# The raw weights w1 and w2 exchange buffers, and the tables of the first pass are sent for two at a time

### What does this kernel compute?

```python
e = stack([tbl_t[ids[:, t]] for t in range(26)], axis=1)        # 26 tables, rows of 128
combined = concatenate([dense[:, None, :], e], axis=1)          # 2048 x 27 x 128
inter = einsum('bfd,bgd->bfg', combined, combined)
z = concatenate([dense, inter[:, iu, ju]], axis=1)              # 351 pairs of each sample
h = concatenate([z, dense], axis=1)                             # 607 values
h = maximum(h @ W1 + b1, 0)                                     # 512
h = maximum(h @ W2 + b2, 0)                                     # 256
y = h @ W3
```

### What does the change do?

It does two things. SP waits, ahead of each table u from 2 on, until both DMAs of table u-2 have landed. And w1 and w2 exchange places: w2 goes into the `gram` buffer and is sent for as soon as lo of T9 is made, without waiting for the gathers; w1 goes into the `pairs` buffer, which is made larger, and is sent for when it was before. ACT splits w2 first and then takes the first two gram blocks, splits w1, and takes the other two. DVE makes lo of w2 ahead of the one-hots of step 1, and sets the constant columns of `pairs` behind lo of w1; ACT's wait for these columns moves from ahead of the loop into it. Nothing is computed differently, and the number of instructions and bytes is the same.

```diff
+                if u >= 2:
+                    sp.wait_ge(table_ready[u - 2], 2 * 16)
                 load_table(u)
...
             spread_ids(1, 0)
+            sp.wait_ge(lo_made, ONE)
+            sp.dma_start(w2_raw, w2.rearrange("(k p) n -> p k n", p=P)).then_inc(w2_ready, 16)
             for g in range(NG):
                 sp.wait_ge(gathered[1][g], 16 * GROUP)
-            sp.wait_ge(lo_made, ONE)
             sp.dma_start(w1_raw, w1[D:D + 3 * P, :].rearrange("(k p) n -> p k n", p=P)).then_inc(w1_ready, 16)
...
-            sp.dma_start(w2_raw, w2.rearrange("(k p) n -> p k n", p=P)).then_inc(w2_ready, 16)
...
ACT
+            act.wait_ge(w2_ready, 16)
+            act.activation(w2_sb[0][:, :, :], w2_raw, ACT.Copy).then_inc(w_hi_made, 1)
+
+            act.wait_ge(w_lo_made, 1)
+            for u in range(2):
+                take_gram(0, 0, u)
             act.wait_ge(w1_ready, 16)
             act.activation(w1_sb[0][:, 0:3, :], w1_raw, ACT.Copy).then_inc(w_hi_made, 1)
-
-            act.wait_ge(w_lo_made, 1)
-            for i in range(2):
-                for u in range(2):
-                    take_gram(0, i, u)
+            for u in range(2):
+                take_gram(0, 1, u)
             act.wait_ge(w1_summed, 1)
             act.activation(w1_sb[0][:, 3, :], w1_dense, ACT.Copy).then_inc(w_hi_made, 1)
-            act.wait_ge(w2_ready, 16)
-            act.activation(w2_sb[0][:, :, :], w2_raw, ACT.Copy).then_inc(w_hi_made, 1)
-            act.wait_ge(columns_made, 2)
...
                 take_slots(b, 0, 1)
+                act.wait_ge(columns_made, 2)
                 take_turn(b - 1, 0)
DVE
             dve.wait_ge(w_hi_made, 1)
-            dve.tensor_tensor(w1_sb[1][:, 0:3, :], w1_raw, w1_sb[0][:, 0:3, :].bitcast(f32), ALU.subtract)\
+            dve.tensor_tensor(w2_sb[1][:, :, :], w2_raw, w2_sb[0][:, :, :].bitcast(f32), ALU.subtract)\
                .then_inc(w_lo_made, 1)
             make_table(1, 0)
             make_table(1, 1)
...
             dve.tensor_tensor(w1_dense, w1_dense, w1_twice[:, :], ALU.add).then_inc(w1_summed, 1)
             dve.wait_ge(w_hi_made, 2)
+            dve.tensor_tensor(w1_sb[1][:, 0:3, :], w1_raw, w1_sb[0][:, 0:3, :].bitcast(f32), ALU.subtract)\
+               .then_inc(w_lo_made, 1)
+            dve.wait_ge(w_lo_made, 2)
+            dve.memset(pairs[:, :, FILLED:FILLED + 1], 1.0).then_inc(columns_made, 1)
+            dve.memset(pairs[:, :, FILLED + 1:COLUMNS], 0.0).then_inc(columns_made, 1)
+            dve.wait_ge(columns_made, 2)
+            dve.wait_ge(w_hi_made, 3)
             dve.wait_ge(w1_summed, 1)
             dve.tensor_tensor(w1_sb[1][:, 3, :], w1_dense, w1_sb[0][:, 3, :].bitcast(f32), ALU.subtract)\
                .then_inc(w_lo_made, 1)
...
```

More of the change, by code:

```diff
@@ L118, in build @@
         gram = sb("gram", [P, SIDE, 2, QUADS])
-        pairs_home = sb("pairs", [P, max(SHARE * COLUMNS, max(CHUNKS) * D)])
+        pairs_home = sb("pairs", [P, max(SHARE * COLUMNS, max(CHUNKS) * D, 3 * H1)])
         pairs = pairs_home[:, 0:SHARE * COLUMNS].rearrange("l (j c) -> l j c", j=SHARE)
@@ L140, in build @@
         w1_dense = h2[:, :, :].rearrange("p a n -> p (a n)")
-        w1_raw = gram_row[:, 0:3 * H1].rearrange("p (k n) -> p k n", k=3)
-        w2_raw = pairs_row[:, 0:N1 * H2].rearrange("p (k n) -> p k n", k=N1)
+        w1_raw = pairs_row[:, 0:3 * H1].rearrange("p (k n) -> p k n", k=3)
+        w2_raw = gram_row[:, 0:N1 * H2].rearrange("p (k n) -> p k n", k=N1)
         whole = CHUNKS[0] * D
@@ L610, in _ @@
                .then_inc(w_lo_made, 1)
[L611 to L617, removed]
             dve.wait_ge(vectors_ready, 2 * 16)
```

### What did one profiled run look like?

The page is one execution under the profiler, slowest core; times in us unless marked ns, Lnnn a source line. Parts: engine busy times, 40 slices in busy tenths (PEclk is TensorE's granted clock), DMA queues, the critical chain, the costliest instruction groups (busy, mean ns, idle before and its releaser), DMA issues.

```text
span 379.7 us, 15229 instructions
## 1 busy us (share of the span) xinstructions
PE 340.2 (90%) x6472; PEld 325.0 (86%) x6472; DVE 243.6 (64%) x308; ACT 147.4 (39%) x305; POOL 248.6 (65%) x265
## 2 busy tenths in 40 slices
PE   0078676999999999999999999999999999999996
PEld 0077565999889997999989998999989998999996
DVE  3559766797547926597357936597357926696133
ACT  2246543543334314533335224533334315523431
POOL 6737778777777777777777776677767776770000
PEclk9999998999999999999999999999999999999999
DMA  7985729543232424233233432333232332110000
GB/s 167 244 196 158 173 71 288 160 111 103 57 96 78 111 77 92 76 89 96 64 98 79 104 87 67 82 94 87 71 86 76 111 80 60 49 48 7 0 2 1
DMA packets 20607, 36.05 MB, mean 95 GB/s; under 512 B 7698, under 2 KB 9490, under 8 KB 20596
## 3 DMA queue, kind: packets, MB, share of 16 engines
q1 hardware_dynamic: 12260, 18.84, 18.3%
q0 software_dynamic: 8192, 16.79, 17.5%
q10 hardware_dynamic: 144, 0.26, 0.6%
HBM read 35.87 MB, written 0.01 MB: 94 GB/s over the span
## 4 chain that ended last, share of the span: by engine, by line
PE 83%; DMA 6%; DVE 4%; issue 3%; SPq 1%; ACT 1%; POOL 1%; DVEq 0%; POOLq 0%
PE oh_ps L672 39%; PE work_ps L698 14%; PE work_ps L745 11%; PE tr_ps L683 6%; PE work_ps L787 5%; PE work_ps L710 3%; DMA emb_t<-table 3%; DVE onehot L526 2%; DVE lo L539 1%; PE work_ps L727 1%; DMA gram<-w 1%; DMA pairs<-table 1%; SPq L240 1%; POOL emb L315 1%; DMA emb<-table,ids_sb 1%
## 5 line engine op out<-in xcount | busy, mean ns | idle before, releaser
L315 POOL DMA_INDIRECT emb<-table,ids_sb x256 | 247.7, 968 | 92.1 <-issue 77.8
L526 DVE TENSOR_TENSOR onehot<-ids_b,rows_ps 125x1024 fp32r<-125x1024 int32 (+1 forms) x160 | 189.9, 1240 | 35.2 <-PE oh_ps L672 29.6
L672 PE MATMUL oh_ps<-onehot,hi 125*128 125x256 f32 x656 | 166.2, 292 | 28.9 <-issue 21.2
L672 PE MATMUL oh_ps<-onehot,lo 125*128 125x256 f32 x656 | 161.1, 284 | 0.0
L672 PEld LDWEIGHTS oh_ps<-onehot,hi 125*128 125x128 f32 x656 | 126.0, 192 | 32.6 <-issue 22.6
L672 PEld LDWEIGHTS oh_ps<-onehot,lo 125*128 125x128 f32 x656 | 126.4, 193 | 0.0
L377 ACT ACTIVATE emb_t<-oh_ps 128x256 f32<-128x256 f32 x80 | 51.2, 643 | 107.7 <-PE oh_ps L672 106.0
L698 PE MATMUL work_ps<-emb_t 128*32 128x26 f32 x4096 | 55.8, 196 | 7.5 <-ACT gram L398 3.5
L698 PEld LDWEIGHTS work_ps<-emb_t 128*32 128x32 f32 x4096 | 47.2, 110 | 16.4 <-issue 9.1
L566 DVE SCALAR_TENSOR_TENSOR top_in<-work_ps,top_in 128x512 fp32r<-128x512 f32 x14 | 9.6, 688 | 56.1 <-ACT top_in L420 56.1
L393 ACT ACTIVATE emb_t<-tr_ps 128x512 f32<-128x512 f32 x64 | 43.3, 748 | 0.0
(11 more groups left out here) (108 smaller groups left out, 237.7 us busy)
## 6 DMA issues: line engine op xcount, KB each, us to landing
ids_b<-ids_t SPq DMA_DIRECT2D x39, 256.0 KB
emb<-table,ids_sb POOLq DMA_INDIRECT x256, 2.5
emb_t<-table SPq DMA_DIRECT2D x3, 448.0 KB
dense_sb<-dense_t SPq DMA_DIRECT2D x8, 128.0 KB
emb<-table SPq DMA_DIRECT2D x2, 448.0 KB
gram<-table SPq DMA_DIRECT2D x2, 448.0 KB
pairs<-table SPq DMA_DIRECT2D x2, 448.0 KB
gram<-w SPq DMA_DIRECT2D x1, 768.0 KB
```

The lines of the kernel that those rows point to most:

```text
L315: pool.indirect_dma_start(emb[:, i, s, :], None, tables[t], bass.IndirectOffsetOnAxis(ap=ids_sb[:, i, t:t + 1], axis=0),).then_inc(gathere ...
L526: dve.tensor_tensor(onehot[:, n % ONEHOT_BUFFERS, 0:h, :], ids_b[0:CHUNK_ROWS, u, :].unsqueeze(1).to_broadcast([CHUNK_ROWS, h, PAIR]), row ...
L672: mm = pe.matmul(oh_ps[u % 2][:, 0, :], part[:, CHUNK_BASE[u] + chunk, :], onehot[:, (HALVES * u + s) % ONEHOT_BUFFERS, c, :], start=chunk ...
```

### How long did it take before?

| | |
|---|---|
| median of 3 runs | 379.1 us (377.99, 379.1, 379.31) |
| the profiled execution's own time | 381.57 us |
| its span | 379.7 us |
| busy: PE, PEld, POOL, DVE, ACT | 340.2, 325.0, 248.6, 243.6, 147.4 us |
| chain that ended last | PE 83%, DMA 6%, DVE 4%, issue 3% |
| DMA, mean over the span | 95 GB/s |

### What did the forecast say?

The first 76 us were taken as bound by PE's code-fetching branches and by POOL's gather stream, level with PE at 75.6 us. Gains 3.2 and 0.6 less 1.2 gave 2.6 us: 379.1 to 376.5, range 373.3 to 380.3.

### What happened to the run time?

New time over old: 0.9947, so faster.

The changed kernel takes **377.72 us** (median of 5 runs, 376.47 to 378.27) against 379.1 (5 runs beside them, 377.99 to 379.46): ratio 0.9947, 95% interval 0.9923 to 0.9972, so 1.1 to 2.9 us less; the two medians alone are 1.4 us apart (0.9964). Forecast were 376.5 and 2.6 us, with 373.3 to 380.3 as the range. The two profiled spans differ by more than the medians, 379.7 against 376.1: a profile is one execution, and that of before took 381.57 us, more than any of the five above.

What follows compares the result with a forecast made beforehand.

Steps and rivals of the forecast that it cites:

- What holds PE at the start: In turn 0, PE's long branches over gram blocks fetch code through DMA engines; last took 8.56 us, first unit at 21.22.
- Rival A: Start: code fetch waits as before, DMA share staying near 1 with two tables in flight; gain there 0, 379.7 us, 27%.
- Its size: Start: third branch taken as 5.4 us, gain 3.2, bounds 0 to 5.1; PE's first unit at 18.0.
- the second stays 7.15: Start: PE's second branch, asked for at 5.0 with T0, T1 and ids queued, keeps 7.15 us, to 12.2.
- POOL's 17th gather shift with it ... and would start at 26: Second half-step: lo of T3 and T4 and this gather, at 29.18 before, shift with PE's earlier first unit.
- 5.4 us of long gathers: POOL's 17th to 48th gathers: 31 regular steps take 38.4 us; 5.4 more go where a gather takes longer.
- The weights: Third gram block: w2 sent early removes PE's 3.46 us pause save 0.1, but PE then waits for the 48th gather.
- The gathers' own gain: POOL's gathers around the weights: DVE operations cost them 2.5 us before, 1.8 in the new order; gain 0.6.
- The clock: Second four transposes, turn 1: a 3.3 us pause brings half clock over 2.75 us; loss 1.2, bounds 0 and 1.5.
- my reading that 2.68 us do not bring the clock down: PE pauses before the change: half clock came after 3.46 us, not after 2.68; the new pause was nearer the former.
- That PE and POOL are level: At 75.6 us, PE's transposes meet the 48th gather, so a PE that comes earlier waits there.
- The sum: At the level point: 3.2 from the start plus 0.6 from the gathers, less 1.2 for the clock: 2.6 us.

Runs made afterwards that it cites:

- Run 3: Kernel before, with the four gram blocks behind one If instead of four, without the waits or the w1/w2 exchange: ratio 1.0014 against the kernel before.
- run 5: The changed kernel once more, for a second profile and new times: ratio 0.9924 against the kernel before.
- run 2: Changed kernel without SP's waits between tables, so only the exchange of w1 and w2: ratio 0.9966 against the kernel before.
- run 7: Changed kernel with one table in flight, each sent for when the one just ahead has landed: ratio 1.0029 against the kernel before.
- run 8: Changed kernel with three tables in flight, each sent for when the one three places ahead has landed: ratio 0.9982 against the kernel before.
- run 1: Kernel before plus only SP's waits between the tables, w1 and w2 as before: ratio 0.9946 against the kernel before.
- run 4: Changed kernel with tables' low parts made by subtracting row numbers in PSUM, one input in SBUF, values not the reference's: span 374.7 in one timed execution.
- run 6: Changed kernel, with ACT copying raw T0 to T8 into PSUM, where DVE's subtraction reads them: ratio 0.9938 against the kernel before.
- run 9: Changed kernel, with POOL beginning the second half-step at lo of T3, waiting for lo of T4 before the third group: 0.9889 against the kernel before.
- run 10: Changed kernel with POOL's second half-step begun at lo of T3, and raw T5 to T8 copied through PSUM: ratio 0.9849 against the kernel before.

### Why was the prediction right, and where not?

**What holds PE at the start** was right. Run 3 makes one long branch of three and PE starts at 13.3, where lo of T1 releases it; the table of depths shows the fetch's packet starting later the more is queued. Rival A is refuted: depth matters. It leaned on the rule that an engine takes its queues in turn, a packet at a time (the Trainium skill, "DMA: Bandwidth & Descriptors", Queues, rings and completion order). By that rule alone the depth of another queue would not matter to the fetch, and here its packet waited 1.2 to 5.7 us; the measurement decides.

**Its size** was right within its scatter: 5.4 us taken for the third branch; 3.9 once and 5.9 to 6.3 six times measured. The first unit was put at 18.0 and came at 15.4 in the profile after and at 18.5 in the second. The step "the second stays 7.15" was near: 6.1 to 7.2.

**The step that failed is "POOL's 17th gather shift with it ... and would start at 26"**, with 5.4 us of long gathers counted behind it and none before. I had seen what makes a gather long and counted it for the weights only. With the tables sooner, DVE's subtractions fall among the first 16 gathers, which now lose 4.6 and 1.2 us in the two profiles of the changed kernel (0.5 before). How much depends on phases: run 3 started soonest, at 13.3, and lost 3.4. In the first profile it pushed the 16th to 25.09, and then PE stood 5.88 us for its landing. So a start 5.8 sooner gave the 17th gather only 1.95 (27.23), and one 2.7 sooner gave 2.6 (run 5, at 26.60). That the gather was 5.7 us from issue to landing, with T7 sent 1.05 us behind it, I did not test apart.

**The weights.** Right that the pause of 3.46 us is hidden behind the gathers: alone, the exchange moves it to the transposes (run 2). The gathers' own gain, 0.6 in the sum (its own terms, 2.5 - 1.8, give 0.7), was 1.0 to 1.7 in five profiles with the new order (long gathers from the 33rd to the 48th lost 2.5 us before, 0.8 to 1.5 in the changed kernel and runs 2, 5, 7 and 8); the kernel that only has the waits still lost 2.2. That term was too small.

**The clock.** The pause at the level point was put at 3.3 us and the loss at 1.2. It was 0.28 in one profile, with no drop there (the 5.88 and 2.35 us had been waited in the first pass), and 1.93 in the other, with half clock from 72.4 for 3.4 us. What that cost can be read: from the second four transposes at the level point to the end of the span it is 303.6 to 304.2 us before, after, and in runs 1, 2, 4, 6, 8, 9 and 10, and 304.65 in run 5, so 0.4 to 1.1. The term was too large. That the drop can follow a wait for the 48th gather was right. But my reading that 2.68 us do not bring the clock down was not a bound, and the length of the one pause does not decide: half clock came behind 1.93 (run 5), 2.35 (the first profile), 2.57 (run 2) and 2.73 (run 1), and full clock stayed behind 2.20 (run 8, at 75.68), 2.23 (run 5, at 46.38) and 2.68 (before).

**That PE and POOL are level** is right for the kernel before and explains why neither part is worth its pause. The waits are worth 0.5% alone, the exchange 0.3%, both together 0.5 to 0.8%; the intervals are too wide to say whether the parts add. I expected the waits alone to lose their gain to the gram pause; it was 2.04 us there and left 1.1 to 3.0.

**The sum** was 2.6; measured were 1.4 by the medians and 1.1 to 2.9 by the interval, and 2.0 to 3.8 in the second set. In the profiles the level point came 3.3 and 4.0 us sooner, where the 48th gather was to gain 3.8, and the clock cost nothing and 0.4 to 1.1, so the spans are 3.6 and 3.4 shorter, both above 2.6. The first gathers were left out, the weights' term was too small and the clock's too large; that these errors went against each other is luck. The executions timed in the first set gained less than the profiles, and no trace shows which term is smaller there.

### What carries over to other kernels?

A branch over a large block of code is a transfer, and it competes with the loads that one sends first: hold back loads that nobody wants yet, but no further than the point where the next table comes late. Before counting a pause as won, look for another engine's unbroken stream that ends at the same time; the version that also shortened that stream won 1.5%, the change 0.5 to 0.8%. Two profiles of one kernel can differ by 3 us at the start and by nothing at the end, so a step is compared over several executions.

### What did the hardware show that I had not expected?

A jump over a block of code takes as long as its fetch has to wait. The fetch itself is one packet of 0.9 to 1.8 us, by its share of the engines; it started 1.2 us after the branch with T2 queued (the changed kernel, first profile) and 5.7 us after it with T2 to T6 queued (before). And such jumps have a second effect: with four branches the 512 matmuls of the gram blocks ran in turn 1 without a pause for code; with one they stood 11 us in it (run 3).

An indirect DMA of POOL waits at its start while DVE reads two inputs from SBUF, and not when one of the two is in PSUM, at the same shape and length: the longest of the first 32 took 1.10 us in run 4 and 1.96 in the changed kernel, where most take 0.94.

With two tables in flight slightly more bytes were moved from 10 to 18 us than with all queued: 249 to 269 GB/s at a DMA share of 0.99 to 1.02 in the seven profiles, 238 to 247 at 1.05 and 1.06 before and in runs 2 and 3. From 2 to 10 us the two do not part (228 to 251 against 214 to 244). The changed kernel, to be set beside the earlier trace rows:

```profile
10.00:18.00 8.00, 2.60 (x12) 2.60 (x13) 4.04 (x5) 3.17 (x3) 6.48 (x6) 1.00 1.00 252
```
